# W1 stationary and streamed for 23 expert tiles, context products of the last attention moved ahead, slot attention's turn re-ordered

**Profiler page.** How to read it: one execution, slowest core, us unless ns; L and a number is a source line. 1 busy time by engine, 2 the same in 40 slices (tenths; PEclk the granted TensorE clock), 3 DMA queues, 4 the chain that set the end, 5 groups by cost and what they waited for, 6 DMA issues and landing times.

```text
span 1545.4 us, 18867 instructions
## 1 busy us (share of the span) xinstructions
PE 1297.7 (84%) x6050; PEld 760.5 (49%) x6051; DVE 771.4 (50%) x2122; ACT 437.5 (28%) x842; POOL 290.6 (19%) x310
## 2 busy tenths in 40 slices
PE   5999999999348799899998639999768889799993
PEld 3534334334234344444443526667545555688862
DVE  7373573563964255556652502222266563255546
ACT  2212212212052244435434103333132211233320
POOL 2100100100121000000000031111011555155550
PEclk9999999999677699999998569999875689899997
DMA  9999992000100000000100851110106622355536
GB/s 314 338 337 330 330 334 87 0 0 0 30 25 1 1 1 1 0 1 1 31 1 1 309 196 34 34 34 29 64 31 208 204 83 89 98 160 158 157 120 263
DMA packets 136659, 171.35 MB, mean 111 GB/s; under 512 B 8464, under 2 KB 124944, under 8 KB 136464
## 3 DMA queue, kind: packets, MB, share of 16 engines
q1 hardware_dynamic: 126992, 143.81, 30.2%
q0 software_dynamic: 9600, 26.65, 4.8%
HBM read 68.11 MB, written 102.32 MB: 110 GB/s over the span
## 4 chain that ended last, share of the span: by engine, by line
PE 69%; DVE 16%; ACT 4%; DMA 3%; issue 3%; POOL 3%; SPq 2%; DVEq 0%; ACTq 0%; POOLq 0%
PE psum L1873 11%; PE psum L1212 5%; PE psum L1196 5%; PE psum L2046 5%; PE psum L1000 5%; PE psum L2102 3%; PE psum L1864 2%; PE psum L1017 2%; DVE arena L2626 2%; DVE arena L2448 2%; PE psum L2079 2%; PE psum L2032 2%; PE psum L2126 2%; PE psum L1901 2%; POOL xs L870 2%
## 5 line engine op out<-in xcount | busy, mean ns | idle before, releaser
L1873 PE MATMUL psum<-arena 128*128 128x512 f32 x432 | 206.4, 617 | 0.0
L2626 DVE TENSOR_REDUCE arena<-psum 128x4 f32<-128x616 f32 x128 | 102.1, 798 | 126.9 <-PE psum L2046 125.6
L2046 PE MATMUL psum<-arena 32*128 32x308 f32 x512 | 112.0, 516 | 24.2 <-DVE arena L2626 22.9
L1873 PEld LDWEIGHTS psum<-arena 128*128 128x128 f32 x432 | 79.0, 195 | 97.8 <-issue 97.8
L1140 POOL DMA_INDIRECT ys<-xnT,arena x96 | 92.1, 960 | 104.6 <-DVE xnT L1106 82.1
L2220 ACT ACTIVATE arena<-psum,arena 128x512 f32<-128x512 f32 x72 | 49.1, 686 | 192.0 <-PE psum L1873 180.1
L2334 ACT ACTIVATE arena<-psum 128x2048 f32<-128x2048 f32 x40 | 75.0, 1874 | 76.9 <-PE psum L2083 59.9
L1000 PE MATMUL psum<-arena,xn 128*128 x384 | 90.7, 390 | 1.4 <-ACT xn L1051 0.9
L1212 PE MATMUL psum<-arena,xn 128*128 x384 | 88.6, 385 | 2.0 <-ACT xn L1258 2.0
L1196 PE MATMUL psum<-arena,side 128*128 x192 | 88.1, 602 | 1.0 <-ACT side L1251 0.6
L2046 PEld LDWEIGHTS psum<-arena 32*128 32x128 f32 x512 | 41.9, 200 | 92.1 <-DVE arena L2626 61.4
(11 more groups left out here) (397 smaller groups left out, 2245.8 us busy)
## 6 DMA issues: line engine op xcount, KB each, us to landing
xs<-zeros SPq DMA_DIRECT2D x8, 8576.0 KB, 59.5
arena<-in_W SPq DMA_DIRECT2D x16, 1024.0 KB, 14.0
xn<-xs SPq DMA_DIRECT2D x96, 134.0 KB, 2.3
arena<-in_gate_up SPq DMA_DIRECT2D x4, 2048.0 KB, 15.7
arena<-ys SPq DMA_DIRECT2D x4, 2048.0 KB, 15.3
arena<-in_down SPq DMA_DIRECT2D x4, 1024.0 KB, 15.4
xs<-zeros SPq DMA_DIRECT2D x1, 3120.0 KB, 16.4
side<-xs SPq DMA_DIRECT2D x24, 130.0 KB, 2.2
```

Source lines behind the costliest of these rows:

```text
L1873: ins = pe.matmul(bank[dict(hn=4, r=5, z=6, xn=7)[k]][:], lhs[:, cols], r, start=(start and n == 0), stop=(stop and n == len(w) - 1))
L2046: ins = pe.matmul(bank[4 + i][:, 0:2 * M].rearrange("p (h m) -> p h m", h=2), qhT[rows, n % 3, c, t * P:(t + 1) * P], keys[rows, l, c, b, ...
L2626: dve.tensor_reduce(neg[:, n % 2, t, 2 * pair:2 * pair + 2, 2 * c:2 * c + 2], psum[:, 4:6, 0:2 * M].rearrange("p b (h m) -> p b h m", h=2) ...
```

**Old kernel.**

| what | us |
|---|---|
| time, median of 3 runs (1555.96 to 1561.25) | 1556.6 |
| the profiled execution: its own time, its span | 1547.1, 1545.4 |
| PE busy, DVE busy in the span | 1297.7 (84%), 771.4 (50%) |
| one slot turn (first score product at 162.96, of the next turn at 276.07) | 113.1 |
| PE idle ahead of the second group's scores in a turn, after the last new slots (L2474) | 1.53 |
| square sums of one group on PE (16 passes at the head of a turn) | 1.84 |
| PE idle between routing and the first expert tile | 25.8 |
| expert tiles on PE, first row to last (910.88 to 1111.31) | 200.4 |
| one 1024 KB weight load of the experts, median from issue to landing | 14.0 |

**Computes.**

```python
# block 0, attention: slots (x) compete for 154 keys, three turns of a GRU
for _ in range(3):
    scores = einsum(q(rmsnorm(slots)), k) * SCALE
    attn = softmax(scores, axis=-2)                     # over the slots
    attn = attn / (sum(attn, axis=-1) + EPS)            # over the keys
    slots = gru_cell(einsum(attn, v), slots, ...)
# block 2, feed-forward: one of 8 experts per token
logits = xf @ Wr.T + br;  expert_idx = argmax(logits)
h = relu(einsum('td,efd->etf', xf, W1) + b1)            # 256 -> 1024
y = einsum('etf,edf->etd', h, W2) + b2                  # 1024 -> 256
out = y[expert_idx, arange]
# block 3, attention: one head, weights rounded to multiples of max|W| / 128
qp, kp, vp = q @ quant(Wq) + bq, k @ quant(Wk) + bk, v @ quant(Wv) + bv
out = softmax(qp @ kp.T / sqrt(256)) @ vp
```

**Patch.** The hidden product of an expert tile has W1 stationary, 128 of its columns at a time, so that its output comes out turned; the second set of transposes and the copy ahead of it go. W1 is no longer resident: two buffers hold one tile's expert each, loaded tile by tile. 23 tiles replace 24. The context part of the last attention, and the load of its weights, stand ahead of the expert tiles. In slot attention, scores wait group by group, the spreads alternate two banks, the row sums of the four groups share one bank in strips of 32 rows, are inverted two groups at a time and spread by small products; the last turn is unrolled, without the square sums of a next one. The cut diff:

```diff
-NT2 = T + E2
+NT2 = T + E2 - 1
...
-        sinv_rep = diag[:, 0].rearrange("p (k b n) -> p k b n", k=2, b=B)
+        sinv_rep = diag[:, 0, 0:2 * B * 32].rearrange("p (k b n) -> p k b n", k=2, b=B)
...
+        inv_row = spread[:, 0]
+        share32 = carve(P)
...
-        W1 = arena[:, 0:E2 * C * F2].rearrange("p (e n) -> p e n", e=E2)
-        W2 = arena[:, E2 * C * F2:].rearrange("p (e n) -> p e n", e=E2)
+        W1 = arena[:, 8192:8192 + 2 * C * F2].rearrange("p (u n) -> p u n", u=2)
+        W2 = arena[:, 16384:].rearrange("p (e n) -> p e n", e=E2)
...
+            def load_weight(i, u):
+                e = sp.value_load(route[5]["expert"][0:1, bass.ds(i, 1)], min_val=0, max_val=E2 - 1)
+                sp.dma_start(W1[:, u].rearrange("p (c n) -> p c n", c=C), weight(d["W1"][bass.ds(e * D, D), :])).then_inc(w1_tile[u], 16)
+
+            sp.wait_ge(*expert_ready.at(5, 1))
+            load_weight(0, 0)
+            load_weight(1, 1)
...
+                sp.wait_ge(*hidden_done.at(5, 2 * q + 2))
+                load_weight(q + 2, u)
...
-            def hidden(i, u, e):
+            def hidden(i, u, turn):
+
                 pe.wait_ge(*inT_ready.at(5, i + 1))
-                for h in range(2):
+                pe.wait_ge(w1_tile[u], 16 * turn + 16)
+                for k in range(8):
                     for c in range(C):
-                        ins = pe.matmul(bank[2 + h], xinT[:, u, c * P:(c + 1) * P],
-                                        W1[:, e, c * F2 + h * 512:c * F2 + h * 512 + 512] if isinstance(e, int) else
-                                        arena[:, bass.ds(e * (C * F2) + (c * F2 + h * 512), 512)],
-                                        start=(c == 0), stop=(c == C - 1))
-                ins.then_inc(hidden_done.sem, 1)
-
...
-            def turn_hidden(i, u):
-                pe.wait_ge(hpre_copied, i + 1)
-                for k in range(8):
-                    ins = pe.transpose(bank[4 + k // 4][:, k % 4 * P:(k % 4 + 1) * P], hpre[:, u, k * P:(k + 1) * P], ident[:])
...
+                if not isinstance(i, int) or i >= 2:
+                    pe.wait_ge(*out_ready.at(5, i - 1))
...
-                now, ahead = expert_of(i), expert_of(i + 1)
-                hidden(i + 1, 1 - u, ahead)
+                hidden(i + 1, 1 - u, turn - 1 + u)
                 turn_in(u, turn)
-                output(i, u, now)
-                turn_hidden(i + 1, 1 - u)
...
-            def copy_hidden(i, u):
-                dve.wait_ge(*hidden_done.at(5, i + 1))
-                dve.tensor_copy(hpre[:, u], psum[:, 2:4].rearrange("p b n -> p (b n)")).then_inc(hpre_copied, 1)
...
-            pe.wait_ge(*inT_ready.at(5, NT2))
-            pe.wait_ge(*out_ready.at(5, NT2))
+            pe.wait_ge(*expert_ready.at(5, 1))
+            pe.wait_ge(*logits_read.at(5, G))
+            pe.wait_ge(*slots_ready.at(5, 1))
...
-                if g == 0:
-                    pe.wait_ge(ctx6_ready, 5)
-                else:
+                if g:
...
+        sums_bank = (0, 2, 3, 1)
...
-                def spread_group(q, j):
-
-                    pe.wait_ge(diag_ready, it * G + j + 1)
-                    if j >= 1:
-                        pe.wait_ge(spread_copied, it * 8 + j)
-                    pe.matmul(bank[1][:], ones[:], diag[:, q % 2], start=True, stop=True).then_inc(spread_ready, 1)
+            def turn(it):
+                def spread_group(q):
+
+                    pe.wait_ge(diag_ready, it * G + q + 1)
+                    if q >= 2:
+                        pe.wait_ge(spread_copied, it * 6 + q - 1)
+                    pe.matmul(bank[(q + 1) % 2][:], ones[:], diag[:, q % 2], start=True, stop=True).then_inc(spread_ready, 1)
 
                 for q in range(G):
-                    if q == 0:
-                        pe.wait_ge(h_ready, it * 8 + 2)
-                    elif q == 1:
-                        pe.wait_ge(h_ready, it * 8 + 8)
+                    pe.wait_ge(h_ready, it * 8 + 2 * q + 2)
+                    if q == 1:
+                        pe.wait_ge(gate_read["hn"], it * 8 + 8)
+                        pe.wait_ge(gate_read["r"], it * 8 + 8)
                     elif q == 2:
                         for _ in square_sums(it, G - 1):
                             pass
-                    if q == 3:
+                        pe.wait_ge(gate_read["z"], it * 8 + 8)
+                        pe.wait_ge(gate_read["xn"], it * 8 + 8)
+                    elif q == 3:
                         for k in range(G):
-                            spread_group(k, k)
+                            spread_group(k)
+                        pe.wait_ge(scores_scaled, it * 8 + 2)
...
-                def row_sums(q):
-
-                    j, b = 4 + q, q // GB
-                    n0 = (q % GB) * GN
+                        gate_block(k, cols, [vWs[:, b]], [e_main[:, b, n0:n0 + GN]], False, True).then_inc(gate_done[k], 1)
+
+                def row_sums(b):
+
                     pe.wait_ge(sinv_spread, it * B + b + 1)
-                    pe.wait_ge(spread_copied, it * 8 + max(4, j - 1))
-                    dst = bank[(q + 1) % 2][:]
-                    pe.matmul(dst, sinv_rep[:, 0, b], e_main[:, b, n0:n0 + GN], start=True, stop=False)
-                    pe.matmul(dst, sinv_rep[0:MR, 1, b], e_rem[0:MR, b, n0:n0 + GN], start=False,
-                              stop=True).then_inc(spread_ready, 1)
-
-                recurrent_part(0, 0)
+                    if b == 0:
+                        pe.wait_ge(spread_copied, it * 6 + 4)
+                    for i in range(GB):
+                        q = b * GB + i
+                        pe.matmul(bank[1][32 * q:32 * q + 32], sinv_rep[:, 0, b], e_main[:, b, i * GN:(i + 1) * GN],
+                                  start=True, stop=False, tile_position=(0, 32 * q))
+                    for i in range(GB):
+                        q, rows = b * GB + i, slice(32 * i, 32 * i + MR)
+                        ins = pe.matmul(bank[1][32 * q:32 * q + 32], sinv_rep[rows, 1, b], e_rem[rows, b, i * GN:(i + 1) * GN],
+                                        start=False, stop=True, tile_position=(32 * i, 32 * q))
+                    ins.then_inc(spread_ready, 1)
+
+                def spread_sums(b):
+
+                    pe.wait_ge(spread_copied, it * 6 + 4 + b + 1)
+                    for q in range(b * GB, (b + 1) * GB):
+                        rows = slice(32 * q, 32 * q + 32)
+                        ins = pe.matmul(bank[sums_bank[q]][:], share32[rows], inv_row[rows], start=True, stop=True,
+                                        tile_position=(32 * q, 0))
+                    ins.then_inc(spread_ready, 1)
+
+                recurrent_part(0, 0, blocks=("hn", "r"))
                 row_sums(0)
+                recurrent_part(0, 0, blocks=("z",))
                 row_sums(1)
-                row_sums(2)
                 recurrent_part(0, 1, blocks=("hn",))
+                spread_sums(0)
                 input_part(0, 0)
                 recurrent_part(0, 1, blocks=("r", "z"))
-                row_sums(3)
                 input_part(0, 1)
+                spread_sums(1)
                 for q in range(1, G):
                     recurrent_part(q, 0)
                     input_part(q, 0)
-                    sums = square_sums(it + 1, q - 1)
-                    recurrent_part(q, 1, sums)
-                    input_part(q, 1, sums)
+                    recurrent_part(q, 1)
+                    if it is not last_turn:
+                        for _ in square_sums(it + 1, q - 1):
+                            pass
+                    input_part(q, 1)
+
+            with pe.Fori(0, ITERS - 1) as it:
+                turn(it)
+            turn(last_turn)
...
+                def row_sums_kept(b):
+                    rows = slice(64 * b, 64 * b + 64)
+                    dve.wait_ge(spread_ready, it * 8 + 4 + b + 1)
+                    ch.step(dve.tensor_scalar(inv_row[rows], bank[1][rows], RMS_EPS, None, ALU.add))
+
+                def row_sums_inverted(b):
+                    rows = slice(64 * b, 64 * b + 64)
+                    ch.settle()
+                    dve.reciprocal(inv_row[rows], inv_row[rows]).then_inc(spread_copied, 1)
 
                 def attention(q):
                     b, n0 = q // GB, (q % GB) * GN
-                    dve.wait_ge(spread_ready, it * 8 + 4 + q + 1)
-                    dve.tensor_scalar(spread[:, q], bank[(q + 1) % 2], RMS_EPS, None, ALU.add).then_inc(spread_copied, 1)
-                    dve.wait_ge(spread_copied, it * 8 + 4 + q + 1)
-                    ch.step(dve.reciprocal(spread[:, q], spread[:, q]))
-                    ch.settle()
-                    dve.tensor_tensor(e_main[:, b, n0:n0 + GN], e_main[:, b, n0:n0 + GN], spread[:, q], ALU.mult)
-                    dve.tensor_tensor(e_rem[0:MS, b, n0:n0 + GN], e_rem[0:MS, b, n0:n0 + GN], spread[0:MS, q],
+                    dve.wait_ge(spread_ready, it * 8 + 6 + b + 1)
```

(99 more changed lines are left out.)

92 lines of the change are left out of this document (48 added, 44 removed).

**Outcome.** New time over old: 0.963, so faster.

The changed kernel takes 1503.0 us in the median (four runs, 1493.8 to 1510.4) against 1556.3 before (four runs, 1555.7 to 1561.3). The recorded ratio is 0.963, with a 95% interval of 0.959 to 0.967; the quotient of the two medians, 0.966, lies in it. The prediction was 1500, with a range of 1480 to 1532.

The account below looks back on a forecast made before the run. The prediction took TensorE to bound both rewritten stages. Its gains, 21 + 6 (slot attention) + 26 + 3 (tiles) + 14 (boundary) = 70 us, less some 13 for new waits, gave 1500 us, range 1480 to 1532.

Parts of the forecast that it names:

- Expert tiles, 26 us predicted and 3 for the end of the last tile: Expert tiles: transposes go, 7.2 us for 23 tiles against 7.99 for 24; last tile no longer waits for its turned hidden layer.
- Boundary, 14 us: Boundary to the last attention: combine starts when gathered data lands, near 1120, instead of 1133.89 behind VectorE's context work; 14 us.
- The moved context work fits in the wait for the scatter of the tokens: Before the expert tiles: the last attention's context work is done in the 25.8 us scatter wait.
- The last turn without square sums, 6 us: Slot attention, last turn: dropping the square sums saves about 6 us more.
- I estimate 7 us a turn, 21 in all: Slot attention, three turns of 113.1 us: scores follow each group, two reciprocals instead of four, row-sum columns halved.
- The 13 us taken off for new waits: Whole kernel: some 13 us deducted from the summed gain for streamed weights and reciprocals still in the slot head.
- The strongest way to slower: Expert tiles: each 1 MB W1 load arrives late, 14 us landing; 12 us tiles, kernel near 1616; slower chance 0.04.

**Why the prediction was right in its sum and wrong in one term.**

The main cause of the 53.3 us is the expert tiles, and in them the operand order: with the tokens stationary again and only the eight transposes and their copy put back, the kernel took 1525.7 us, 22.6 more than the changed one, and a tile went from 7.25 to 7.98 us. Next comes the boundary: with the context work behind the tiles again the kernel took 1519.4 us, 16.4 more. Last comes slot attention: with it alone as it was the kernel took 1512.2 us, 9.2 more. These three make 48.2 us; the dropped 24th tile, about 8 us at the old pace, was not tried by itself. Together that is 56 us, and the stages of the traces give 56.9 (30.1 + 15.9 + 10.9), against 53.3 measured. The gap of 3.6 us is open; single executions of the kernel before differ by more in the code behind these stages (403.3 to 418.9 us).

- **Expert tiles, 26 us predicted and 3 for the end of the last tile: right.** The price of a pass of 128 columns with its weight load was taken from the transposes, 0.11 us; it measured 0.112. The tiles took 170.3 us instead of 200.4.
- **Boundary, 14 us: right, measured 15.9.** VectorE's context work was what the combine waited for; with it moved, the combine starts 3.3 us after the gather is issued instead of 17.8.
- **The moved context work fits in the wait for the scatter of the tokens: right.** PE still waited 8.6 us for the first tile after it.
- **The last turn without square sums, 6 us: right.** Its turn took 104.0 us against 112.9 for the one before it, 8.8 less: 5.5 for three groups of 1.84 us, and nearly all of the rest for two falls of the clock, about 1.7 us each, that the turn before it has and this one has not. With the passes spread it took 102.3 us against 109.3.
- **"I estimate 7 us a turn, 21 in all": the step that failed.** It is the gain in slot attention from two removed waits of TensorE (1.53 and 2.24 us), two reciprocals instead of four and cheaper row sums. The first two turns took 112.6 and 112.9 us against 114.1 and 113.1. PE's idle time did fall, in the second turn from 5.9 to 2.7 us, although waits of 1.1 us before the row sums and 1.4 us behind the reciprocals came new. But its busy time rose by 3.0 us, at a granted clock of 0.94 instead of 0.98, which the estimate did not reckon with. The change gathers the square sums, four passes at a time between the gate products before, into sixteen single-column passes in a row; right behind six of nine such groups the granted clock fell to 0.50 for some 3.4 us. The stage had nine falls instead of three. With only the passes spread again the stage had two, the second turn took 109.3 us, and the kernel 1494.7 us instead of 1503.0 in the median, with overlapping intervals. Even then the turn was 3.9 us shorter than before, 2.4 in idle time and 1.5 in work, so 7 us was too high without the clock as well.
- **The 13 us taken off for new waits, of the streamed W1 and of the reciprocals: right in size, and that is largely luck.** The streamed W1 never held up a tile. What was missing is in slot attention, which gave 10.9 us instead of 27. Of these 16 us, 7.4 came back in the stage when the passes were spread (329.5 to 322.1): about half is the clock, which the prediction does not name. The rest is the estimate itself; in it is the wait behind the reciprocals, which the prediction does name, 1.4 us a turn, 4 in all.
- **The strongest way to slower, tiles of 12 us from late W1 loads: did not happen.** Its 14.0 us for a load to land came from sixteen loads issued one after the other. A streamed load issued at 923.37 is, by the program's order, for the product that started at 933.28 without a wait, so it had landed within 9.9 us. The queue issued a load every 7.25 us, some 0.4 us each, and while the tiles run the queues moved 168 GB/s against up to 385 GB/s in the stretch from 880 to 900 us of the kernel before.

**What to carry to other kernels.**

Before transposing a product's output, look whether swapping the two operands gives it turned: the columns are the same, and here a 128-column pass took 0.112 us with its weight load, as a transpose did. Work that does not depend on a stage belongs in that stage's transfer wait, when it stands ahead of the next stage on an engine that works in order. When TensorE's waits are removed, read the granted clock beside the idle time, and try single-column passes spread between wide products before collecting them in one block: spread, they took about the same time here, and seven of nine falls of the clock were gone.

**What the runs showed of the hardware.**

The granted clock fell behind sixteen single-column passes, 1.84 us in which PE counts as busy in every record; that was not expected. It fell at the same places in all three profiles of kernels with this slot attention (the changed one, the one with the context work behind the tiles and the one with the tokens stationary: near 86, 117, 137, 171, 199, 229, 270, 284 and 311 us), so it mostly follows the program. Not wholly: in one of the later profiles of the kernel before, the third fall came near 311 us instead of 325, where PE had been busy without a wait since 296; four passes took 3.68 us there instead of 1.98. What makes the clock fall stays open.

In two of three profiles of the kernel before, and in all five of the changed kernel and its variants, the queue's loop over the last layer's experts shows register loads and checks that take up to 0.7 us, where their medians are 0.27 and 0.02. One profile had none of them, and its last stretch was 13.5 to 15.6 us shorter than in the other two profiles of the same kernel. The cause stays open. The Trainium skill's page "Runtime: NRT & Kernel Launch", section "Instruction fetch mechanics", says that a taken branch out of the loaded pages makes the engine wait for the fetch; no run here shows whether that is what happens in this loop.
